# Gates of four wide pieces of a dense part made around the first three slots of the expert loop's second half

### Which function is being tuned?

```python
x = x + _layernorm(mixer(_layernorm(x)))          # gated linear recurrence over T
def ffn(x):                                        # E = 32, K = 4, H = 128, I = 96, 4096 tokens
    scores = sigmoid(x @ gate_w.T)
    _, ids = top_k(scores + e_bias, K)
    w = take_along_axis(scores, ids, 1); w = w / w.sum(1)
    combine = zeros((T, E)).at[arange(T)[:, None], ids].add(w)
    g = einsum('th,ehi->tei', x, w1)
    u = einsum('th,ehi->tei', x, w3)
    return einsum('tei,eih->th', silu(g) * u * combine[:, :, None], w2)
x = x + _layernorm(ffn(_layernorm(x)))
```

### What was edited?

Pieces 0 to 3 get their two gate matmuls, their silu and the product of the two around the slots 0 to 2 of the second half (two pieces ahead of slot 0, one ahead of slot 1, one ahead of slot 2), in banks 4 to 7, which these slots do not yet use. The products wait in a part of the second half's gather buffer. In the dense part these four are multiplied by the share alone, in place, and added to the output; the loop of pieces runs from 4. Six steps of VectorE's weights, which stood ahead of the second half, stand behind its slots 0 to 2. The side work between the pieces is numbered anew, most of it four pieces later, and what stood at the last pieces comes behind the loop. One semaphore (c_shift) is merged into another.

```diff
@@ -151,6 +151,9 @@
         share3 = xn[:].rearrange("p j c -> p (j c)")[:, 0:D * 3 * E].rearrange("p (j n e) -> p j n e", j=D, n=3)
         share_all, share_left = (n[0:3 * E, 0:D * P] for n in pair)
 
+        EARLY, EARLY_AT = 4, [(0, 1), (2,), (3,)]
+        early = [yk[1][:, TH[1] - 3:, :, :].rearrange("p j k c -> p (j k c)")[:, e * WIDE[0]:(e + 1) * WIDE[0]] for e in range(EARLY)]
+
         w2p = xn2_all[:, 0:PIECES, :]
         accT = [gx[:, 0:WIDE[0]], hn[:, 0:WIDE[1] // P, :].rearrange("p j c -> p (j c)")]
         acc = [hT[:, 0:WIDE[0]].rearrange("p (j c) -> p j c", c=C), hn[:, WIDE[1] // P:2 * WIDE[1] // P, :]]
@@ -206,10 +209,10 @@
 
         s_yk = [sem(f"s_yk{g}") for g in range(G)]
         s_three, s_fourth = sem("s_three"), sem("s_fourth")
-        a_first, c_sum, c_ve, c_std, c_rstd, c_shift, a_last, c_fin = (sem(n) for n in (
-            "a_first", "c_sum", "c_ve", "c_std", "c_rstd", "c_shift", "a_last", "c_fin"))
+        a_first, c_sum, c_ve, c_std, c_rstd, a_last, c_fin = (sem(n) for n in (
+            "a_first", "c_sum", "c_ve", "c_std", "c_rstd", "a_last", "c_fin"))
         d_gu, d_silu, d_act, d_in, d_y, v_comb = (sem(n) for n in ("d_gu", "d_silu", "d_act", "d_in", "d_y", "v_comb"))
-        d_turn, v_share = sem("d_turn"), sem("v_share")
+        d_turn, v_share, d_share = sem("d_turn"), sem("v_share"), sem("d_share")
         s_out = sem("s_out")
 
         def ge(eng, s, n):
@@ -232,6 +235,8 @@
 
         def gates_of(e):
 
+            if e < EARLY:
+                return bank[4 + e % 2][:, 0:WIDE[0]], bank[6 + e % 2][:, 0:WIDE[0]]
             if e < PIECES:
                 return ps_dg[e % 2][:, 0:WIDE[0]], ps_du[e % 2][:, 0:WIDE[0]]
             both = bank[e % DEEP]
@@ -672,6 +677,13 @@
 
             most = []
 
+            def gate_piece(e):
+
+                i, here = place(e)
+                act.wait_ge(d_gu, 2 * e + 1 + e // PIECES)
+                ge(act, d_act, free_for(e))
+                act.activation(silu_e[i][:, here], gates_of(e)[0], ACT.Silu).then_inc(d_silu, 1)
+
             def slot(h, t, i, on):
 
                 p = i % 2
@@ -695,6 +707,8 @@
                 for t in range(FIXED[h]):
                     if h == 0 and t == 20:
                         most.append(steps_value(act, 1))
+                    for e in EARLY_AT[t] if h and t < 3 else ():
+                        gate_piece(e)
                     slot(h, t, t % BODY, stages(t))
                     if h == 0:
                         late(t)
@@ -724,7 +738,7 @@
 
             def norm_last(g, n, pair):
 
-                act.wait_ge(c_shift, n + 1)
+                act.wait_ge(c_rstd, 2 * n + 2)
                 end = min(2 * pair + 2, routed(g))
                 for j in range(2 * pair, end):
                     t = g * GT + j
@@ -735,41 +749,38 @@
 
             def between(e):
 
-                if e < TH[0]:
-                    weighted(e // GT, e % GT)
-                if 15 <= e < 19:
-                    weighted(GH, e - 15)
-                if e == 19:
+                if EARLY <= e < EARLY + TH[0]:
+                    weighted((e - EARLY) // GT, (e - EARLY) % GT)
+                if 19 <= e < 23:
+                    weighted(GH, e - 19)
+                if e == 23:
                     root_last(0)
-                if e in (21, 22, 23):
-                    norm_last(e - 21, 0, 0)
-                    norm_last(e - 21, 0, 1)
-                if e == 24:
-                    norm_last(3, 0, 0)
+                if e in (24, 26, 27):
+                    norm_last(e - 24 - e // 26, 0, 0)
+                    norm_last(e - 24 - e // 26, 0, 1)
                 if e == 25:
                     turned_back(0)
-                if e in (27, 29, 31, 33):
-                    weighted(5, (e - 27) // 2)
-                if e == 38:
+                if e == 28:
+                    norm_last(3, 0, 0)
+                if e in (31, 33, 35, 37):
+                    weighted(5, (e - 31) // 2)
+                if e == 42:
                     root_last(1)
                     root_last(2)
-                if 40 <= e < 44:
-                    norm_last(4 + (e - 40) // 2, 1, e % 2)
-                if e in (44, 45):
-                    weighted(6, e - 44)
+                if 44 <= e < 48:
+                    norm_last(4 + (e - 44) // 2, 1, e % 2)
 
             def turned_back(n):
 
                 act.wait_ge(d_y, PIECES * (n + 1))
                 act.copy(accT[n], ps_out[n]).then_inc(d_turn, 1)
 
-            for e in range(HALVES * PIECES):
-                i, here = place(e)
-                act.wait_ge(d_gu, 2 * e + 1 + e // PIECES)
-                ge(act, d_act, free_for(e))
-                act.activation(silu_e[i][:, here], gates_of(e)[0], ACT.Silu).then_inc(d_silu, 1)
+            for e in range(EARLY, HALVES * PIECES):
+                gate_piece(e)
                 between(e)
             act.preload_act_table(ACT.Sqrt)
+            for j in range(by_act(6)):
+                weighted(6, j)
             turned_back(1)
             for j in range(by_act(7)):
                 weighted(7, j)
@@ -1260,6 +1271,9 @@
             def aside(h, t):
 
                 if h:
+                    if t < 3:
+                        weights(2 * t + 10)
+                        weights(2 * t + 11)
                     if t < 6:
                         packed_rows(1, t + 1)
                     if 2 <= t < 9:
@@ -1306,11 +1320,17 @@
                     if t % 4 == 3:
                         weights(t - 15 + (t - 16) // 4)
 
+            def early_piece(e):
+
+                i, here = place(e)
+                dve.wait_ge(d_silu, e + 1)
+                dve.wait_ge(d_gu, 2 * e + 2)
+                dve.tensor_tensor(early[e], silu_e[i][:, here], gates_of(e)[1], ALU.mult).then_inc(d_act, 1)
+
             for h in range(HALVES):
-                if h:
-                    for n in range(10, 16):
-                        weights(n)
                 for t in range(FIXED[h]):
+                    for e in EARLY_AT[t] if h and t < 3 else ():
+                        early_piece(e)
                     if h == 0 and t == 20:
                         most.append(steps_value(dve, 1))
                     if h and 3 <= t < 3 + BODY:
@@ -1346,8 +1366,8 @@
                 at = slice(LAST[n][0], LAST[n][1])
                 dve.wait_ge(c_std, n + 1)
                 dve.reciprocal(rstd3[:, at], std3[:, at]).then_inc(c_rstd, 1)
-                dve.wait_ge(c_rstd, n + 1)
-                shift(shift3[:, at], mv3[:, at, :], rstd3[:, at]).then_inc(c_shift, 1)
+                dve.wait_ge(c_rstd, 2 * n + 1)
+                shift(shift3[:, at], mv3[:, at, :], rstd3[:, at]).then_inc(c_rstd, 1)
 
             def add_last(g):
                 dve.wait_ge(a_last, g + 1)
@@ -1380,38 +1400,32 @@
 
             def between(e):
 
-                if 4 <= e < 16:
-                    sums(e // 4 - 1, e % 4)
-                if e in (14, 15):
-                    sums(3, 2 * e - 28)
-                    sums(3, 2 * e - 27)
-                if e == 20:
+                if EARLY + 4 <= e < EARLY + 16:
+                    sums((e - EARLY) // 4 - 1, (e - EARLY) % 4)
+                if e in (20, 21):
+                    sums(3, 2 * e - 40)
+                    sums(3, 2 * e - 39)
+                if e == 24:
                     inverse_last(0)
-                if 19 <= e < 23:
-                    sums(4, e - 19)
                 if 23 <= e < 27:
-                    add_last(e - 23)
-                if e == 29:
+                    sums(4, e - 23)
+                if 27 <= e < 31:
+                    add_last(e - 27)
+                if e == 31:
                     stats_d(0)
-                if e == 30:
+                if e == 32:
                     spread_d(0)
-                if 34 <= e < 38:
-                    sums(5, e - 34)
-                if e == 40:
+                if 38 <= e < 42:
+                    sums(5, e - 38)
+                if e == 43:
                     inverse_last(1)
-                if e == 41:
+                if e == 44:
                     inverse_last(2)
                     norm_d(0)
-                if e == 42:
+                if e == 45:
                     add_d(0)
-                if 42 <= e < 46:
-                    weigh_in_6(e - 42)
-                if e == 45:
-                    add_last(4)
-                if e == 46:
-                    add_last(5)
-                if e == 47:
-                    two_sums(6, by_act(6))
+                if 45 <= e < 48:
+                    weigh_in_6(e - 45)
 
             done = 3 * (G - 2)
 
@@ -1445,19 +1459,24 @@
                 dve.scalar_tensor_tensor(out=rows[:, 0:n, 0, :], in0=rows[:, 0:n, 0, :], scalar=1.0, in1=rows[:, 0:n, 1, :],
                                          op0=ALU.mult, op1=ALU.add).then_inc(c_sum, 1)
 
-            dve.wait_ge(v_share, 11)
-            for e in range(HALVES * PIECES):
```

(77 more changed lines are left out.)

### What does the profiler show before the change?

One profiled execution on the slowest core, in us unless ns is written; L12 is line 12 of the kernel. 1 busy time (PEld: TensorE's weight loads), 2 busy tenths in 40 slices (PEclk: granted clock), 3 DMA queues, 4 the chain that ended last, 5 costly groups with the idle time before them and its releaser, 6 DMA issues.

```text
span 339.7 us, 6547 instructions
## 1 busy us (share of the span) xinstructions
PE 275.5 (81%) x1495; PEld 220.2 (65%) x1496; DVE 253.0 (74%) x958; ACT 215.5 (63%) x558; POOL 234.6 (69%) x273
## 2 busy tenths in 40 slices
PE   4565675674763889999998999999999999999960
PEld 2233352543443779889787988888776676899730
DVE  3778689767998577697347988644578887977796
ACT  6938766899833645555544556555588678865752
POOL 4396777777777777777743777777777777777600
PEclk9985679589855999999997999999999999999975
DMA  4999999951113355677646999776521211422222
GB/s 110 327 315 287 281 268 293 304 148 55 48 46 116 113 178 179 191 220 211 200 133 171 253 247 299 204 204 188 151 57 46 53 48 46 134 69 54 69 73 63
DMA packets 83999, 54.81 MB, mean 161 GB/s; under 512 B 8032, under 2 KB 80512, under 8 KB 83968
## 3 DMA queue, kind: packets, MB, share of 16 engines
q1 hardware_dynamic: 57472, 30.85, 33.3%
q0 software_dynamic: 6912, 14.17, 14.7%
q10 hardware_dynamic: 19584, 9.44, 9.8%
HBM read 25.07 MB, written 29.36 MB: 160 GB/s over the span
## 4 chain that ended last, share of the span: by engine, by line
PE 38%; POOL 31%; issue 12%; DVE 6%; DMA 5%; ACT 4%; SPq 2%; POOLq 0%; ACTq 0%; DVEq 0%
POOL xs_dram L433 31%; PE bank L1795 7%; PE bank L1806 7%; PE bank L1800 7%; PE bank L1726 5%; DMA xb<-xs_dram 4%; PE bank L1762 4%; PE bank L1721 2%; PE bank L1743 2%; PE bank L1570 1%; SPq L333 1%; DMA wi_raw<-in_L_attn_Wi_dram 1%; DMA xs_dram<-xn_all,row_xs 1%; DVE yk L1425 1%; PE bank L1788 1%
## 5 line engine op out<-in xcount | busy, mean ns | idle before, releaser
L442 POOL DMA_INDIRECT yk<-ys_dram,row_ys x108 | 106.0, 981 | 40.6 <-issue 26.8
L433 POOL DMA_INDIRECT xs_dram<-xn_all,row_xs x108 | 107.9, 999 | 36.3 <-issue 32.4
L1726 PE MATMUL bank<-w,xbT 128*128 x288 | 61.1, 336 | 0.0
L681 ACT COPY xbT<-bank 128x256 f32<-128x256 f32 x72 | 26.8, 373 | 33.8 <-PE bank L1721 32.5
L1194 DVE TENSOR_TENSOR act_a<-silu,bank 128x192 f32<-128x192 f32 x72 | 25.3, 352 | 29.0 <-ACT silu L684 27.3
L1726 PEld LDWEIGHTS bank<-w,xbT 128*128 128x128 f32 x288 | 46.6, 196 | 0.3
L1762 PE MATMUL bank<-w2s,aT 96*128 x288 | 45.8, 281 | 0.1
L1762 PEld LDWEIGHTS bank<-w2s,aT 96*128 96x128 f32 x288 | 37.7, 191 | 2.1 <-issue 1.5
L1806 PE MATMUL bank<-at_at,xn_all 128*128 128x384 f32 (+1 forms) x96 | 35.6, 453 | 2.9 <-DVE at_at L1459 2.8
L684 ACT ACTIVATE silu<-bank 128x192 f32<-128x192 f32 x72 | 23.8, 331 | 20.4 <-PE bank L1726 20.0
L1721 PE MATMUL bank<-ident,xb 128*128 128x128 f32 x144 | 29.7, 285 | 7.9 <-issue 5.4
(11 more groups left out here) (225 smaller groups left out, 514.0 us busy)
## 6 DMA issues: line engine op xcount, KB each, us to landing
xb<-xs_dram SPq DMA_DIRECT2D x144, 64.0 KB
ys_dram<-yb ACTq DMA_DIRECT2D x72, 128.0 KB, 2.4
xs_dram<-zeros SPq DMA_DIRECT2D x2, 2048.0 KB, 14.8
ys_dram<-zeros SPq DMA_DIRECT2D x1, 2816.0 KB, 13.5
ys_dram<-zeros SPq DMA_DIRECT2D x1, 2560.0 KB, 17.5
x_sb<-in_L_attn_x_dram SPq DMA_DIRECT2D x8, 256.0 KB, 5.0
xs_dram<-xn_all,row_xs POOLq DMA_INDIRECT x108
yk<-ys_dram,row_ys POOLq DMA_INDIRECT x108, 2.5
```

Of the source, the lines that this page charges most:

```text
L433: pool.indirect_dma_start(out=xs[h], out_offset=bass.IndirectOffsetOnAxis(ap=row_xs[:, j, k:k + 1], axis=0), in_=xn2_all[:, j, :], in_offs ...
L442: pool.indirect_dma_start(out=yk[h][:, j - h * TP, k, :], out_offset=None, in_=ys[h], in_offset=bass.IndirectOffsetOnAxis(ap=row_ys[:, j, ...
L681: act.copy(xbT[:, p, :, :].rearrange("c b t -> c (b t)"), ps_xbT[p][:, 0:2 * P]).then_inc(b_xc[h], 1)
L1726: ins = pe.matmul(ps_gu[o][:, b * 2 * I:(b + 1) * 2 * I].rearrange("t (w a i) -> t w a i", w=2, a=1), xbT[:, o, b, :], w13[:, :, bass.ds(e ...
```

### How long did it take before?

| | before |
|---|---|
| median of 3 runs | 342.83 us (341.98 to 343.14) |
| profiled execution | 341.52 us, span 339.7 us |
| TensorE busy | 275.5 us (81%) |
| VectorE busy | 253.0 us (74%) |
| ScalarE busy | 215.5 us (63%) |
| GpSimd busy | 234.6 us (69%) |
| TensorE in 245 to 260, 260 to 280, 280 to 300, 300 to 320 us | 15.00, 20.00, 19.51, 20.00 us busy |
| granted TensorE clock, 176 to 180, 180 to 184, 184 to 188 us | 1.00, 0.57, 1.00 |
| 108 gathers of GpSimd, one | 0.98 us |

### What did the forecast say?

TensorE was taken to bound the dense part, VectorE the end. Of 5.2 us taken out, with 2.2 us of delay at the second half, about 1 us reaches the end: 341.8 us, range 339.8 to 344.2.

### Faster or slower?

Faster: a run takes 0.7% less time than it did.

| | before | after |
|---|---|---|
| median of 15 runs | 343.14 us (341.37 to 344.52) | 340.53 us (337.99 to 342.45) |
| ratio | | 0.993, 95% interval 0.9904 to 0.9957 |
| profiled execution | 341.52 us, span 339.7 us | 341.19 us, span 339.4 us |
| first half's last matmuls begin | 176.70 us | 178.12 us |
| dense part's first matmul begins | 242.80 us | 245.92 us |

A forecast was written before the change was run, and what follows sets the result against it.

The forecast's parts named there:

- the gap at the half boundary is half free, and the clock will hold: Second half's start: TensorE waits 0.90, 0.54, 0.16 us, then runs at half clock; eight matmuls (5.2 us) fill it, clock holds.
- TensorE alone: Fourth slot of the second half: 5.2 - 1.6 - 1.5, about 2 us late, counting only TensorE.
- VectorE makes the second half 2.4 us late, and little is recovered; 2.2 us taken: Second half's start: products 2.2 us plus 1.6 idle, less 1.4 idle filled; VectorE saturated until about 193 us.
- at the end VectorE takes over and only about 3.2 of the 5.2 us are left there: Kernel's end: VectorE works without pause; paired sum ends near 327.9 instead of 328.9 us; about 1 us reaches the end.
- Piece 43's pair: VectorE's two multiplications near the end: start at old piece 39's 314.7 us plus 0.2 and the 2.2 of delay.
- The work behind it: VectorE's pairs, norms, weighings and sums from piece 43's pair to the paired sum's end: about 10.8 us.

### Why was the prediction right, and where its sizes were off?

**The outcome and its main cause.** The kernel went from 343.14 to 340.53 us (ratio 0.993, interval 0.9904 to 0.9957). The cause is TensorE's dense part: eight gate matmuls of 0.65 us each were taken out of a stage in which TensorE sets the pace. With the side work numbered as the change numbers it but nothing made early, the kernel took 98.8 us from the dense part's first matmul to the end; with the gates of four pieces made early it took 93.5 us, 5.3 us less, which is the whole of 8 x 0.65 = 5.2 us. Single profiles agree well in this stage: 93.2 to 93.5 us in all five with pieces made early, 96.9 and 97.0 us in the two with the old numbers and none made early. The later numbers of the side work, tried alone on the kernel before, made it slower (ratio 1.0062, 1.0033 to 1.0092; 98.8 against 96.9 us in that stage). Between that kernel and the changed one lie 1.0062 - 0.993, an estimated 4.5 us of whole runs (3.1 to 5.9 from the two intervals); the 5.3 us less the 1.7 us that the boundary took back, 3.6 us, is within it. So the dense part and the end won 3.4 us net, and the boundary between the halves took 1.7 us of it back (67.8 against 66.1 us from the first half's last matmuls to the dense part, in the profiles of before and after). The difference, 1.7 us, lies inside the measured 1.5 to 3.3 us.

**Forecast: the gap at the half boundary is half free, and the clock will hold. Right.** Eight matmuls were put into a place where TensorE had waited for blocks and had then run at half clock. The granted clock there went from 0.57 to 1.00 and a group of expert matmuls from 1.49 to 0.82 us. The fourth slot began 1.7 us later in relation to the first half's last matmuls (9.0 against 7.3 us), where about 2 us were forecast for TensorE alone. That the held clock is part of the low price at these first slots is seen from both sides. With the early gates cut to 8 of 384 columns the clock fell to 0.50 and the fourth slot came 9.7 us after the first half's last matmuls, 0.7 us later than with the full gates, though almost all of the added work was gone. With 1.95 us of unused matmuls in the gap of the old kernel the clock stayed at 1.00 and the fourth slot came after 7.1 us, against 7.3 and 8.4 us without them. For the whole stretch up to the dense part it is not shown: that took 67.9 us with the narrow gates, 67.8 us with the full ones, and in the old kernel 67.8 us with the unused matmuls, where TensorE then waited 1.91 us for a later block, against 66.1 and 66.8 us without them. The Trainium skill says in "TensorE: Matmul & The Clock Gate", in Part 1 on the HAM clock gate, that the throttled state is the default and activity releases it. These traces agree: 1.00 with the full gates, 0.57 behind the waits of the old kernel.

**Forecast: VectorE makes the second half 2.4 us late, and little is recovered; 2.2 us taken. Right, within the scatter of the trace.** The first slots were 1.7 us late, and after a new wait of 0.41 us for VectorE's product the sixth was 2.35 us late. VectorE itself was 2.7 us late at the third slot (its multiplication came 11.6 us after the first half's last matmuls, 8.9 us before), where 2.4 were forecast. At the dense part 1.7 us were left in the profiles of before and after. The same stretch took 66.1 and 66.8 us in two profiles without the early gates and 67.8, 68.6 and 69.5 us in three with them, a mean difference of 2.2 us. Up to the fourth slot it was 7.3 and 8.4 us without and 9.0, 8.9 and 9.0 us with them, and from there 58.8 and 58.4 us against 58.8, 59.6 and 60.5 us. So a delay at the first slots is steady, and most of the scatter lies behind them. Its cause is open: TensorE's listed waits for blocks there come to about 0.5 us in each of the three. It is not settled how much of the price is VectorE's: with its weights put back ahead of the second half the fourth slot came 1.2 us later still and the stretch took 68.4 us, no different from the others.

**Forecast: at the end VectorE takes over and only about 3.2 of the 5.2 us are left there. Right in direction and nearly in size, with two terms mis-sized that nearly cancel.** The forecast went from VectorE's two multiplications of piece 43, its pair, through VectorE's queue to its paired sum, an addition over 512 columns near the end. From the dense part's first matmul to the end of the paired sum it was 86.1 us before and 82.7 us after, 3.4 us less. Piece 43's pair was put 0.2 us later in relation to that first matmul than the old piece 39's; it came 0.8 us later. The work behind it was put at 10.8 us and took 10.0 us.

**What the forecast left out: ScalarE.** It named VectorE's queue as what sets the end. With two of VectorE's additions behind the loop cut from 1.29 us to 0.29 us in all, VectorE got a wait of 0.67 us for ScalarE's weighing of the last full group, and the stage shortened by 0.3 us. With the table loads and what follows two pieces earlier, the stage took 93.5 us again; VectorE's run began 2.8 us sooner and had 1.74 us more work and a wait of 1.22 us for ScalarE in it, behind a wait of ScalarE's for VectorE of 1.77 us (0.98 in the changed kernel). So the end is a chain over both engines. It passes ScalarE's table loads, 1.28 us each in the trace: two ahead of piece 43 (315.08 and 316.88) and one ahead of the weighings (323.83). That the forecast came near in spite of this is in part luck: ScalarE's weighings ended 0.3 us ahead of VectorE's paired sum. The page "ScalarE: Activation LUTs", section "What ACT_TABLE_LOAD costs", of the Trainium skill gives 1283 ns for the load, and the trace agrees. The same section of the Trainium skill adds 1380 ns of drain at every switch, and here the trace differs: the silu ahead ends at 315.06, the load runs from 315.08 to 316.36, and the square root starts at 316.38.

**The forecast as a whole.** 341.8 us from a base of 342.83 us, a gain of 1.0 us, was on the right side and low: 2.6 us were measured between the medians, and the two profiles, from the first half's last matmuls on, give 1.7 us. Of the 0.7 us between 1.0 and 1.7, 0.2 come from the dense part and the end and 0.5 from the boundary. What lies between 1.7 and 2.6 us is inside the interval, and no trace shows a cause for it. The four other kernels with four pieces made early, each with one thing more changed, came out at ratios of 0.9949 to 0.9977, 0.8 to 1.7 us, so the true gain may well be nearer 1.5 than 2.6 us; the changed kernel itself was not measured again beside them.

### What carries over to other kernels?

Work that is taken out of a stage where one engine is full is won nearly whole (5.3 us here for matmuls of 5.2 us); what it costs is decided where it is put, and here a gap in which that engine waited and then ran at half clock took it for about 1.7 to 2.2 us. When side work is tied to the steps of a loop and steps are taken away in front, expect to pay for numbering it anew: here the new numbers, tried alone, cost 1.9 us against the 5.3 us won. Which of the moves costs it is open; with two of the four steps that had spilled over the loop's end put back into it, and the table loads two pieces earlier, the time stayed the same. When single executions scatter by more than the change is worth, compare traces from one event to another around the change and not by their spans.

### What did the runs show of the hardware?

- Ahead of the second half all these kernels do nearly the same work, and yet the granted clock over the first 60 us lay between 0.72 and 0.85 in the eight profiles, and the first half's last matmuls began between 175.0 and 178.5 us. The two do not go together simply: the latest of them had 0.80 over the first 60 us and 0.82 from 60 to 174 us. That scatter is larger than the change's gain.
- 1.95 us of matmuls of 256 and 384 columns, put ahead of four waits for blocks, kept the clock at 1.00 over the boundary of the old kernel, where it was 0.57 without them; in the new kernel it was 1.00 with the full gates and fell to 0.50 with gates of 8 columns.
- In the old kernel with that filling work one block of the ninth slot came late: the wait for it was 1.91 us, and the clock fell behind that wait (expert matmuls at 1.49 us again, 15 us after those that had taken 0.82 us). The old kernel reached the same slot at nearly the same time (15.4 against 15.2 us behind the first half's last matmuls) and did not wait.
